# Each batch's projection, normalisation, routing and scatter beside the next batch's attention rounds

## The chip, the cores and the metric

One core of one Trainium2 chip runs the whole program in one launch. The metric is device time in microseconds (us). Engines that work beside each other: PE (TensorE, matmuls and turns by a matmul with the identity), DVE (VectorE), ACT (ScalarE), POOL (GpSimd) and SP (SyncE, which issues most of the DMAs). Each engine executes its own instructions in the order of the program and waits on semaphores.

## The reference

A transformer layer on x of 4 batches x 1024 tokens x 128, all in f32:

```python
x = x + attention(layernorm(x))     # 16 heads of 8; k and v through a latent of 64;
                                    # rotary embedding; masked by pages of 32 tokens; times wo
x = x + ffn(layernorm(x))

def ffn(xt):                        # 8 experts, 2 per token
    scores = softmax(xt @ gate_w.T)
    topk_w, topk_i = top_k(scores, 2)
    y = sum over the two: topk_w * ((silu(xt @ gate_k[e]) * (xt @ up_k[e])) @ down_k[e])
    shared = (silu(xt @ sh_gate) * (xt @ sh_up)) @ sh_down
    return y + shared
```

An expert's hidden width is 512, the shared one's 256.

## The kernel before, in words

Everything lies in SBUF with tokens on the 128 partitions (x_all: 32 tiles of 128 tokens). There are five stages.

First, normalisation and the projections for all batches, with the rotary embedding; q and k are split in three bf16 parts and go through DRAM.

Second, attention in rounds. A head group is 4 heads of one batch; there are 16 (NG), four per batch, and ten rounds (NR) for each, 160 in all (LAST). In loop rr PE turns out the scores of round rr + 1 (`score`, L1133), in turn with units of maxima for a later head group (`maxima`, L1096), then adds the values of round rr (`add_values`, L1147). Scores go to a ring of three PSUM banks (4, 5, 6) which ACT empties with Exp (`exps`, L687); the order of all things that pass the ring is written out ahead by `ring_numbers`, and the turns of the maxima (`turn_max`) pass it too, by the table EXTRAS. Units of maxima go through two pairs of banks (0 to 3) and are reduced by DVE (`take`, L873), which also divides the outputs (L883, L886). The minus maxima are split in three bf16 parts on POOL (`split`, L565 to L571) and go through DRAM into rows of q (SP, `max_rows`). A group's maxima are six rounds or more ahead of the scores that want them. In the same rounds SP loads the weights of the experts, and clears x_scr.

Third, for all four batches after the last round: attn is turned and multiplied by wo (`turn_attn`, L1192, L1203), DVE adds it to x and takes statistics (`project_out`, L901, L905), the moments and the root are taken for all 32 tiles at once, DVE normalises (`choose`, L924), PE turns (L1211) and multiplies by the gate (`route`, L1222), DVE finds the two experts (`top`, L936, L940). PE counts with a triangular matrix and a matrix of ones how many tokens of an expert come before each (L1239, L1240), DVE makes out of the counts a place for each token in x_scr, blocks of 128 of one expert behind each other, and POOL scatters the normalised rows there: 64 indirect DMAs of 128 rows (L595).

Fourth, beside the scatter, the shared expert for 8 chunks of 512 tokens: hidden (L1260), Silu (L747), product (L1014), down (L1252), addition (L1016).

Fifth, 71 blocks (NBLK): SP loads a block (L514), PE turns it, multiplies by gate and up weights of the block's expert (L1299, L1300), turns the product (L1278), multiplies by down (L1286), POOL scatters the output to y_scr (L611). At the end both outputs of each token are loaded (L522) and added to x (L1035, L1044).

## Time and profile before

| | us |
|---|---|
| median of 3 runs | 917.09 (915.66 to 917.33) |
| profiled execution | 916.69 |
| its span, first to last instruction | 914.8 |
| PE busy | 731.2 (80%) |
| DVE busy | 583.5 (64%) |
| ACT busy | 489.8 (54%) |
| POOL busy | 247.3 (27%) |

The page cuts the span into 40 slices of 22.9 us. Each digit is a busy share in tenths, PEclk the granted clock of PE in tenths of full speed:

```profile
PE   1875599999999999999987665890299999999970
DVE  5588799999999999999970677330044444444434
POOL 1585011101111111101110030777423333333330
PEclk9996599999999999999999956896599999999995
```

Counted from 1, the rounds are slices 5 to 22, the third and fourth stage slices 23 to 28, the blocks 29 to 39.

### The profile page before, as it was taken

Reading aid. Unit: us, or ns where it says so; the run is one execution under the profiler, and the core shown is the slowest. Engines: PE = TensorE matmul, PEld = TensorE weight load, DVE = VectorE, ACT = ScalarE, POOL = GpSimd, SP = SyncE. Lnnn points to the kernel's source line nnn. Section 1 sums busy time; section 2 is a strip of 40 time slices with the busy share of each in tenths; the row PEclk is TensorE's granted clock in tenths of the full one; section 3 lists DMA queues with packets and bytes.
Section 4 is the critical chain, followed back from the end, with each engine's and each line's share of the span. In section 5 each row is a group of like instructions: output and inputs, shape, how many; then the busy total and the mean of one; then the engine's idle time right before and its main releaser. Section 6 shows DMA issues by size and latency. Waiting matters only on the chain.

```text
span 914.8 us, 15209 instructions
## 1 busy us (share of the span) xinstructions
PE 731.2 (80%) x4993; PEld 356.6 (39%) x4993; DVE 583.5 (64%) x960; ACT 489.8 (54%) x1017; POOL 247.3 (27%) x392
## 2 busy tenths in 40 slices
PE   1875599999999999999987665890299999999970
PEld 0441122222322223222222564550066666666650
DVE  5588799999999999999970677330044444444434
ACT  3573288887878878878888322330033333333320
POOL 1585011101111111101110030777423333333330
PEclk9996599999999999999999956896599999999995
DMA  6135102222222211222211000111211111111109
GB/s 189 58 117 169 41 3 73 72 74 72 74 71 69 61 51 47 65 68 67 74 38 37 0 1 0 47 53 52 58 33 40 43 42 43 43 43 41 39 14 275
DMA packets 62850, 56.16 MB, mean 61 GB/s; under 512 B 8429, under 2 KB 54824, under 8 KB 62780
## 3 DMA queue, kind: packets, MB, share of 16 engines
q1 hardware_dynamic: 57580, 45.51, 18.3%
q0 software_dynamic: 4320, 8.47, 2.8%
q10 hardware_dynamic: 880, 1.28, 0.4%
q8 instruction: 41, 0.67, 0.3%
q14 instruction: 29, 0.24, 0.1%
HBM read 33.26 MB, written 22.48 MB: 61 GB/s over the span
## 4 chain that ended last, share of the span: by engine, by line
PE 57%; DVE 17%; POOL 6%; ACT 6%; issue 5%; DMA 5%; SPq 4%; DVEq 0%; ACTq 0%; POOLq 0%
PE ps L1147 12%; DVE mx L873 11%; PE ps L1133 7%; PE ps L1286 7%; PE ps L1299 7%; PE ps L1300 7%; POOL x_scr L595 6%; PE ps L1096 6%; ACT arena L687 4%; PE ps L1278 3%; SPq L443 2%; PE ps L1108 2%; DMA k_scr<-arena 2%; SPq L522 1%; PE ps L1222 1%
## 5 line engine op out<-in xcount | busy, mean ns | idle before, releaser
L873 DVE TENSOR_REDUCE mx<-ps 128x2 f32<-128x1024 f32 (+3 forms) x352 | 341.2, 1025 | 17.8 <-PE ps L1096 16.3
L687 ACT ACTIVATE arena<-ps 128x512 f32<-128x512 f32 x576 | 295.6, 606 | 38.6 <-PE ps L1133 37.0
L1133 PE MATMUL ps<-arena 51*128 51x512 bf16 (+4 forms) x768 | 181.1, 330 | 24.6 <-ACT arena L687 19.2
L1096 PE MATMUL ps<-arena 48*128 48x512 bf16 (+4 forms) x768 | 176.0, 345 | 21.2 <-DVE mx L873 16.0
L1147 PE MATMUL ps<-arena,v_all 128*9 128x512 f32 (+3 forms) x1536 | 155.1, 491 | 10.2 <-ACT arena L687 10.1
L1027 DVE TENSOR_TENSOR v_all<-v_all,ps 128x512 f32<-128x512 f32 x71 | 48.7, 686 | 119.9 <-PE ps L1300 119.9
L1133 PEld LDWEIGHTS ps<-arena 63*128 63x128 bf16 (+1 forms) x768 | 53.9, 94 | 148.5 <-ACT arena L687 98.8
L611 POOL DMA_INDIRECT y_scr<-v_all,idx_u x71 | 69.2, 975 | 149.4 <-ACT v_all L758 143.2
L565 POOL CAST m_part<-m_neg 16x128 bf16<-16x128 f32 x32 | 8.9, 280 | 346.3 <-ACT m_neg L702 346.3
L1022 DVE COPY v_all<-ps 128x512 f32<-128x512 f32 x71 | 49.1, 692 | 48.5 <-PE ps L1278 48.5
L765 ACT ACTIVATE v_all<-ps 128x512 f32<-128x512 f32 x71 | 42.4, 597 | 68.3 <-PE ps L1299 68.3
L1286 PEld LDWEIGHTS ps<-w_arena,v_all 128*128 128x128 f32 x568 | 69.1, 192 | 22.2 <-issue 22.2
L1286 PE MATMUL ps<-w_arena,v_all 128*128 x568 | 75.2, 276 | 1.7 <-DVE v_all L1022 1.7
L1299 PE MATMUL ps<-w_arena,arena 128*128 x142 | 74.1, 604 | 1.0 <-ACT arena L752 1.0
L595 POOL DMA_INDIRECT x_scr<-arena,place_u x64 | 62.5, 976 | 40.7 <-issue 40.7
L1300 PE MATMUL ps<-w_arena,arena 128*128 x142 | 73.4, 599 | 0.0
L1096 PEld LDWEIGHTS ps<-arena 63*128 63x128 bf16 (+1 forms) x768 | 50.0, 95 | 59.4 <-DVE mx L873 50.1
L752 ACT ACTIVATE arena<-ps 128x128 f32<-128x128 f32 x71 | 19.7, 277 | 67.0 <-PE ps L1273 67.0
L758 ACT ACTIVATE v_all<-ps,v_all 128x128 f32<-128x128 f32 x71 | 26.1, 367 | 47.3 <-PE ps L1286 47.3
L1147 PEld LDWEIGHTS ps<-arena,v_all 128*9 128x9 f32 x1536 | 26.2, 89 | 64.5 <-issue 38.4
L1273 PE MATMUL ps<-ident,v_all 128*128 128x128 f32 x71 | 19.7, 277 | 37.7 <-DMA v_all<-x_scr 37.7
L1278 PE MATMUL ps<-ident,v_all 128*128 128x128 f32 x284 | 42.6, 273 | 0.0
(148 smaller groups left out, 742.9 us busy)
## 6 DMA issues: line engine op xcount, KB each, us to landing
v_all<-x_scr SPq DMA_DIRECT2D x71, 65.0 KB, 1.8
arena<-y_scr SPq DMA_DIRECT2D x16, 256.0 KB, 5.1
x_scr<-zero_sb SPq DMA_DIRECT2D x5, 780.0 KB, 8.8
q_scr<-arena SPq DMA_DIRECT2D x8, 384.0 KB, 3.0
k_scr<-arena SPq DMA_DIRECT2D x8, 384.0 KB, 4.3
arena<-q_scr SPq DMA_DIRECT2D x32, 96.0 KB
arena<-k_scr SPq DMA_DIRECT2D x32, 96.0 KB
x_all<-in_L_attn_x_dram SPq DMA_DIRECT2D x4, 512.0 KB, 8.4
```

Of the source, the lines that this page charges most:

```text
L595: pool.indirect_dma_start(x_scr, bass.IndirectOffsetOnAxis(ap=place_u[i][:, t:t + 1], axis=0), rows[:, i * NT + t], None, bounds_check=PLA ...
L611: pool.indirect_dma_start(y_scr, bass.IndirectOffsetOnAxis(ap=idx_u[:, m % 4:m % 4 + 1], axis=0), yb[:, m % 2], None, bounds_check=TOP * B ...
L687: act.activation(prob[:, rr % 3, j:j + len(prs), 0:w], ps[4 + n % 3][:, 0:len(prs) * w].rearrange("p (j t) -> p j t", t=w), ACT.Exp, scale ...
L873: ins = dve.tensor_reduce(dst[:, :, r:r + n_r, qt % TC], two[:, :, at:at + n_r * w].rearrange("p h (a w) -> p h a w", w=w), AX.X, ALU.max)
L1022: dve.tensor_copy(b_act_t[:, m % 2], ps[5 + m % 2]).then_inc(s_bc, 1)
L1096: ins = pe.matmul(banks[:, 2 * (n % 2) + h, at:at + w], q_op[i % 3][HALF_ROWS * h:HALF_ROWS * h + rows, r, qt * P:qt * P + P], k_op[i % 3] ...
L1133: ins = pe.matmul(ps[4 + n % 3][:, a * w + at:a * w + at + sw], k_op[i % 3][HALF_ROWS * h:HALF_ROWS * h + rows, pr, kt * P:kt * P + P], q_ ...
L1147: ins = pe.matmul(o_ps[32 * j:32 * j + D + 1, W - w:W], v_all[:, i, kt, j * (D + 1):(j + 1) * (D + 1)], prob[:, rr % 3, j, at:at + w], sta ...
L1278: ins = pe.transpose(ps[5 + m % 2][:, c * P:c * P + P], b_act[:, m % 2, c * P:c * P + P], ident[:])
L1286: ins = pe.matmul(ps[7][:, 0:E], b_act_t[:, m % 2, c * P:c * P + P], wd_sb[:, e, c], start=(c == 0), stop=(c == F // P - 1))
L1299: pe.matmul(ps[1 + m % 2], xb_t[:, m % 2], wg_sb[:, e], start=True, stop=True).then_inc(s_bg, 1)
L1300: pe.matmul(ps[3 + m % 2], xb_t[:, m % 2], wu_sb[:, e], start=True, stop=True).then_inc(s_bu, 1)
```

## The change

The third stage is done batch by batch. The steps of batch b are put at fixed offsets from round 40 (b + 1), by four tables: BATCH_EXTRAS for what passes the ring (PE and then ACT), ACT_STEPS, DVE_STEPS and POOL_STEPS. Batches 0 to 2 are thus handled during the rounds of batches 1 to 3; batch 3's offsets lie behind the last round, and between its steps PE, ACT and DVE do the shared expert (PE_SHARED, ACT_SHARED, DVE_SHARED), chunk 0 and 1 at once, 2 to 7 behind the counts of batch 3. 

Who does what changes too. The product with wo is copied by ACT to SBUF and added to x by POOL. ACT normalises, straight into the rows that are scattered; POOL copies them once for the second expert. One copy of the turned rows is kept, in attn's memory. All that leaves PSUM does so by ACT over the ring.

For a place to be known before later batches are routed, each expert has a region of x_scr of 4096 + 128 rows; the counts of former batches (so_far) are added by a matmul. Only the 128 rows behind each region's last token are cleared, at the end (8 DMAs of SP, at rows that it reads from SBUF), and 7 blocks for unused ones. SP reads for each block its row from a table (b_row). The rows of batches 0 to 2 lie in the memory of the down weights, which are loaded when the scatters of batch 2 are done. The core of the diff:

```diff
+REGION = B * T + P
+UNUSED = NE * REGION
+X_ROWS = UNUSED + (NE - 1) * P
...
+BATCH_EXTRAS = ((0, "attn", 0), (1, "wo", 0), (2, "attn", 1), (3, "wo", 1), (10, "x", 0), (11, "x", 1), (13, "logit", 0),
+                (18, "place", 0))
+ACT_STEPS = ((9, "root", 0), (10, "norm", 0), (11, "norm", 1), (18, "exp", 0))
+DVE_STEPS = ((4, "stats", 0), (6, "stats", 1), (7, "moments", 0), (9, "shift", 0), (15, "top", 0), (16, "pick", 0),
+             (19, "weights", 0), (20, "places", 0))
+POOL_STEPS = ((3, "add", 0), (5, "add", 1), (11, "rows", 0), (12, "rows", 1)) + tuple((21 + k, "scatter", k) for k in range(TB))
+END = LAST + 30
+PE_SHARED = {LAST + 4: (("H", 0),), LAST + 14: (("H", 1), ("D", 0)), LAST + 19: tuple(
+    x for n in range(2, NCH) for x in (("H", n), ("D", n - 1))) + (("D", NCH - 1),)}
+ACT_SHARED = {LAST + 11: (0,), LAST + 15: (1,), LAST + 20: tuple(range(2, NCH))}
+DVE_SHARED = {LAST + 10: (("mul", 0),), LAST + 17: (("mul", 1), ("add", 0)), LAST + 21: tuple(
+    x for n in range(2, NCH) for x in (("mul", n), ("add", n - 1))) + (("add", NCH - 1),)}
...
+        rows = view(TOP * TB * ROW, (TOP * TB, ROW), start=2 * NE * F, of=w_arena)
+        rows = [rows, rows, rows, view(TOP * TB * ROW, (TOP * TB, ROW), start=0)]
         silu = view(2 * W, (2, W))
         act_t = view(2 * W, (2, W))
+        xn2_t = attn[:].rearrange("p (n t) e -> p n (t e)", t=TC)
...
+            sp.wait_ge(s_xs, 16 * TOP * TB * (B - 1))
+            for e in range(NE):
+                sp.dma_start(wd_sb[:, e], down_k[e].rearrange("(c p) d -> p c d", p=P)).then_inc(s_ew, 16)
+            sp.wait_ge(s_tr, 1)
+            for e in range(NE):
+                row = sp.value_load(tail_row[0:1, e:e + 1], min_val=0, max_val=UNUSED - P)
+                sp.dma_start(x_scr[bass.ds(row, P), :], zero_sb[:]).then_inc(s_tc, 16)
+            sp.wait_ge(s_be, 1)
+            sp.wait_ge(s_xz, 16)
+            sp.wait_ge(s_tc, 16 * NE)
             sp.wait_ge(s_xs, 16 * TOP * NT)
             for m in range(NBLK):
                 if m >= XB:
                     sp.wait_ge(s_by, m - XB + 1)
                     sp.wait_ge(s_bi, m - XB + 1)
-                sp.dma_start(xb[:, m % XB], x_scr[m * P:m * P + P, :]).then_inc(s_bl[m % XB], 16)
+                row = sp.value_load(b_row[0:1, m:m + 1], min_val=0, max_val=X_ROWS - P)
+                sp.dma_start(xb[:, m % XB], x_scr[bass.ds(row, P), :]).then_inc(s_bl[m % XB], 16)
...
+            def add(b, k):
+                n = 2 * b + k
+                pool.wait_ge(s_ex, AT[("wo", b, k)] + 1)
+                some = x_all[:, n * TC:n * TC + TC]
+                pool.tensor_tensor(some, y_sb[:, k].rearrange("p (t e) -> p t e", e=E), some, ALU.add).then_inc(s_x1, 1)
+            def second_rows(b, k):
+                n = 2 * b + k
+                if k == 0:
+                    pool.iota(rows[b][:, :, E].rearrange("p (i t) -> p i t", i=TOP), pattern=[[B * T, TOP], [P, TB]],
+                              base=b * T, channel_multiplier=1, allow_small_or_imprecise_dtypes=True).then_inc(s_ri, 1)
                 pool.wait_ge(s_xn2, n + 1)
-                if n == 0:
-                    pool.iota(rows[:, :, E], pattern=[[P, TOP * NT]], base=0, channel_multiplier=1,
-                              allow_small_or_imprecise_dtypes=True).then_inc(s_ri, 1)
-                src = xn2[:, n % 2].rearrange("p (t e) -> p t e", e=E)
-                pool.tensor_copy(rows[:, n * TC:n * TC + TC, 0:E], src)
-                pool.tensor_copy(rows[:, NT + n * TC:NT + n * TC + TC, 0:E], src).then_inc(s_xk, 1)
-
-
-            pool.wait_ge(s_xk, NCH)
-            pool.wait_ge(s_ri, 1)
-            pool.wait_ge(s_rw, 2)
-            pool.wait_ge(s_pl, 2)
-            pool.wait_ge(s_xz, 16 * N_CLEAR)
-            for t in range(NT):
+                pool.tensor_copy(rows[b][:, TB + k * TC:TB + k * TC + TC, 0:E],
+                                 rows[b][:, k * TC:k * TC + TC, 0:E]).then_inc(s_xk, 1)
+            def scatter(b, t):
+                if t == 0:
+                    pool.wait_ge(s_xk, 2 * b + 2)
+                    pool.wait_ge(s_ri, b + 1)
+                    pool.wait_ge(s_rw, b + 1)
+                    pool.wait_ge(s_pl, b + 1)
                 for i in range(TOP):
-                    pool.indirect_dma_start(x_scr, bass.IndirectOffsetOnAxis(ap=place_u[i][:, t:t + 1], axis=0),
-                                            rows[:, i * NT + t], None, bounds_check=PLACES - 1).then_inc(s_xs, 16)
+                    pool.indirect_dma_start(x_scr, bass.IndirectOffsetOnAxis(ap=place_u[:, i, t:t + 1], axis=0),
+                                            rows[b][:, i * TB + t], None, bounds_check=UNUSED - 1).then_inc(s_xs, 16)
+            for rr in range(-1, END):
+                for x in EXTRAS.get(rr, []):
+                    if x[0] == "max":
+                        split(*x[1:])
+                for kind, b, k in POOL_AT.get(rr, []):
+                    {"add": add, "rows": second_rows, "scatter": scatter}[kind](b, k)
...
+            def root(b, k):
+                part = slice(b * TB, b * TB + TB)
+                act.wait_ge(s_var, 3 + b)
+                act.activation(rstd[:, part], var[:, part], ACT.Sqrt).then_inc(s_a1, 1)
+            def normalise_rows(b, k):
+                act.wait_ge(s_mo, 3 + b)
+                if 1 <= b < B - 1:
+                    act.wait_ge(s_xs, 16 * TOP * TB * b)
+                for t in range(k * TC, k * TC + TC):
+                    a = b * TB + t
+                    ins = act.activation(rows[b][:, t, 0:E], x_all[:, a], ACT.Identity,
+                                         bias=shift[:, a:a + 1], scale=rstd[:, a:a + 1])
+                ins.then_inc(s_xn2, 1)
...
+                for kind, b, k in ACT_AT.get(rr, []):
+                    {"root": root, "norm": normalise_rows, "exp": exp_top}[kind](b, k)
+                for n in ACT_SHARED.get(rr, ()):
+                    shared_silu(n)
...
+            def weights(b, k):
+                dve.wait_ge(s_ev, b + 1)
+                chain(dve.tensor_reduce(e_sum[:], top_va[:], AX.X, ALU.add))
+                chain(dve.reciprocal(e_sum[:], e_sum[:]))
+                if 1 <= b < B - 1:
+                    dve.wait_ge(s_xs, 16 * TOP * TB * b)
+                dve.tensor_tensor(rows[b][:, :, E + 1].rearrange("p (i t) -> p i t", i=TOP),
+                                  top_va[:, :, 0:TOP].rearrange("p t i -> p i t"),
+                                  e_sum[:].unsqueeze(1).to_broadcast([P, TOP, TB]), ALU.mult).then_inc(s_rw, 1)
+            def places(b, k):
+                dve.wait_ge(s_ex, AT[("place", b, 0)] + 1)
+                chain(dve.tensor_tensor(place[:], cnt[:, 0:TB * NE].rearrange("p (t e) -> p t e", e=NE),
+                                        region[:].unsqueeze(1).to_broadcast([P, TB, NE]), ALU.add))
+                chain(dve.tensor_tensor(pick[:], pick[:], place[:].unsqueeze(1).to_broadcast([P, TOP, TB, NE]), ALU.mult))
+                chain(dve.tensor_reduce(place_f[:], pick[:], AX.X, ALU.add))
+                if b >= 1:
+                    dve.wait_ge(s_xs, 16 * TOP * TB * b)
+                dve.tensor_copy(place_u[:], place_f[:]).then_inc(s_pl, 1)
+                if b == B - 1:
+                    block_tables()
...
+                elif kind == "logit":
+                    pe.wait_ge(s_ex, AT[("x", b, 1)] + 1)
+                    for t in range(TB):
+                        ins = pe.matmul(bank[:, t * NE:t * NE + NE],
+                                        xn2_t[:, 2 * b + t // TC, t % TC * P:t % TC * P + P], gw_t[:],
+                                        start=True, stop=True)
+                elif kind == "place":
+                    pe.wait_ge(s_pk, b + 1)
+                    pe.matmul(bank[:, 0:TB * NE], before_sb[:], picked[:].rearrange("p t e -> p (t e)"),
+                              start=True, stop=False, skip_group_check=True)
+                    pe.matmul(bank[:, 0:TB * NE], ones_sb[:], so_far[:, b].unsqueeze(1).to_broadcast([P, TB, NE]),
+                              start=False, stop=False, skip_group_check=True)
+                    for t in range(TB - 1):
+                        ins = pe.matmul(bank[:, (t + 1) * NE:TB * NE], ones_sb[:],
+                                        picked[:, t].unsqueeze(1).to_broadcast([P, TB - 1 - t, NE]),
+                                        start=False, stop=(b < B - 1 and t == TB - 2), skip_group_check=True)
+                    if b == B - 1:
+                        ins = pe.matmul(bank[:, TB * NE:(TB + 1) * NE], ones_sb[:], so_far[:, B],
+                                        start=False, stop=True, skip_group_check=True)
+                ins.then_inc(s_sc, 1)
...
+            for rr in range(LAST, END):
+                for x in EXTRAS.get(rr, []):
+                    fill(*x)
+                for kind, n in PE_SHARED.get(rr, ()):
+                    {"H": shared_hidden, "D": shared_down}[kind](n)
```

## Rows read from the trace of the kernel before

**Rows 1.** Windows of the whole core: stretch, busy time per engine, granted clock, DMA share:

```profile
core 0: us, PE busy (x) PEld busy (x) DVE busy (x) ACT busy (x) POOL busy (x), PEclk, DMA share, GB/s
446.30:471.00 24.70, 22.60 (x205) 7.22 (x202) 22.55 (x28) 20.00 (x41) 2.78 (x8) 1.00 0.18 43
471.00:506.00 35.00, 28.33 (x235) 7.94 (x232) 6.01 (x11) 28.21 (x56) 1.39 (x4) 1.00 0.11 25
504.70:657.50 152.80, 82.78 (x393) 61.44 (x394) 66.33 (x257) 36.98 (x53) 72.44 (x82) 0.73 0.09 29
657.50:889.40 231.90, 227.88 (x1207) 153.93 (x1207) 97.77 (x142) 88.14 (x213) 82.18 (x142) 0.99 0.15 39
889.40:914.80 25.40, 0.00 (x0) 0.00 (x0) 10.35 (x16) 0.00 (x0) 0.96 (x1) 0.55 0.90 248
520.00:555.00 35.00, 21.64 (x104) 20.79 (x104) 25.52 (x137) 10.39 (x19) 9.90 (x17) 0.55 0.00 1
```

**Rows 2.** Groups by line, 223.9 to 248.6: busy, mean ns, idle before, releaser:

```profile
L873 DVE TENSOR_REDUCE mx<-ps 128x2 f32<-128x1024 f32 (+3 forms) x22 | 21.4, 1026 | 0.7 <-PE ps L1096 0.6
L687 ACT ACTIVATE arena<-ps 128x512 f32<-128x512 f32 x37 | 19.1, 606 | 2.8 <-PE ps L1133 2.7
```

**Rows 3.** Timeline of the middle: start, duration, engine, what, idle before:

```profile
504.74 0.60 ACT L695 ACTIVATE o_sb<-ps 128x512 f32<-128x512 f32 x1 [1.17 <-PE ps L1147]
...
506.44 0.29 DVE L886 TENSOR_TENSOR attn<-ps,o_rec 128x128 f32<-128x128 f32 x1
...
572.46 1.17 POOL L595 DMA_INDIRECT x_scr<-arena,place_u  x1 [21.54 <-issue]
...
653.14 0.97 POOL L595 DMA_INDIRECT x_scr<-arena,place_u  x1 [0.30 <-issue]
655.44 3.67 SPq L514 DMA_DIRECT2D v_all<-x_scr  x8
...
657.50 0.45 PE L1273 MATMUL ps<-ident,v_all 128*128 128x128 f32 x1 [37.66 <-DMA v_all<-x_scr]
```

**Rows 4.** Groups by line and shape, 500 to 660:

```profile
L1222 PE MATMUL ps<-gw_t,arena 128*128 128x8 f32 x64 | 13.7, 346 | 0.0
L1203 PE MATMUL ps<-wo_sb,arena 128*128 128x128 f32 x64 | 8.9, 282 | 2.5 <-DVE x_all L901 2.2 <-ACT arena L722 0.2
L905 DVE BATCH_NORM_STATS2 st<-x_all x32 | 7.9, 294 | 2.0 <-DVE x_all L901 2.0
L1192 PE MATMUL ps<-ident,attn 128*128 128x128 f32 x32 | 4.7, 274 | 0.3 <-DVE gw_t L895 0.3
L722 ACT ACTIVATE arena<-ps 128x512 f32<-128x512 f32 x8 | 4.7, 596 | 8.9 <-PE ps L1192 8.9
L940 DVE FIND_INDEX8 top_i<-top_v,logit 128x8 uint32<-128x8 f32 x32 | 4.4, 160 | 0.0
L936 DVE MAX8 top_v<-logit 128x8 f32<-128x8 f32 x32 | 2.7, 154 | 0.6
L979 DVE TENSOR_TENSOR upto<-upto 128x128 f32<-128x128 f32 x1 | 0.3, 291 | 0.0
L811 DVE TENSOR_TENSOR mean<-st 128x32 f32<-128x32 f32 x1 | 0.2, 215 | 0.0
```

**Rows 5.** Groups by line, 20 to 100, an addition of 128 x 512 on POOL:

```profile
L554 POOL TENSOR_TENSOR w_arena<-w_arena 128x512 f32<-128x512 f32 x16 | 22.9, 1434 | 30.6 <-DVE w_arena L856 30.4
```

**Rows 6.** Timeline of ACT in the first stage, a table load and four normalisations:

```profile
12.29 1.28 ACT L650 ACT_TABLE_LOAD   x1
13.58 0.21 ACT L650 ACTIVATE rstd<-var 128x8 f32<-128x8 f32 x1
...
38.60 1.65 ACT L630 ACTIVATE w_arena<-x_all,shift,rstd 128x128 f32<-128x128 f32 x4
```

**Rows 7.** Timeline of PE, one chunk of the shared expert:

```profile
577.46 3.79 PE L1260 MATMUL ps<-arena,w_arena 128*128 x8
581.09 1.09 PE L1252 MATMUL ps<-w_arena,arena 128*128 128x128 f32 x8
```

**Rows 8.** The line of SP's block loads, duration of an issue in ns:

```profile
L514 SPq DMA_DIRECT2D v_all<-x_scr x71: 319/320/439, 655.4 to 864.8; - x71
```

462 lines of the change are left out of this document (201 added, 261 removed).

## The prediction

> **What bounds the kernel now.** The windows come first [rows 1]: they cut the span into the attention rounds (to about 505 us), a middle stretch of 152.8 us, the loop over 71 expert blocks (231.9 us) and the end (25.4 us). In the rounds the windows show three engines close together: per head group of 24.70 us PE is busy 22.60, DVE 22.55, ACT 20.00. Nothing has much room: 2.1, 2.15 and 4.7 us of idle time per group. Once the maxima are over (471 to 506) DVE falls to 6 of 35 us and a round shrinks. The costliest groups of one such head group [rows 2] show who waits: the maximum reductions have 0.7 us of idle time before them in 24.7 us, so DVE is the engine that waits least, and PE follows it. Three quarters of the PE clock is all that the middle is granted (0.73), and none of its engines is busy for more than 83 of 153 us: it is a stretch of waits. The timeline says for what [rows 3]: attention ends at 506.73, the first scatter of tokens starts at 572.46 and the last at 653.14, then a block is loaded at 655.44 and used at 657.50. So 506.7 to 572.5 is projection, normalisation and routing of all four batches, one after another; then 64 indirect DMAs follow at a spacing of (653.14 - 572.46) / 63 = 1.281 us, which is 82 us; the shared expert is beside them and over by 621. The block loop is PE's: 227.88 of 231.90 us.
>
> **What is removed from the middle.** Three of four batches' projection, normalisation, routing and scatter go into the attention rounds of the next batch, the last stays. I walk the last batch with durations of the rows. I keep the times of this trace.
> - 504.74 to 506.73: copy of the last output, turn, division, as now [rows 3].
> - Two turns of attn (0.6 each), two copies (0.60), two projections of 1.1 (eight instructions at 0.14 a group, weight load and all) [rows 4]; the second needs ACT's copies in order. The second projected half is copied out at about 511.8. The addition to x is now POOL's: the nearest row is POOL's tensor_tensor of the same size, 1.43 in the mean [rows 5]; 513.2. Statistics of the half 1.0, moments six steps of 0.24, root 0.25, reciprocal and shift 0.45: 516.3.
> - Normalising is now ACT's, four instructions in 1.65 us [rows 6]. First half 517.9, turned and copied 519.9, second half 521.5. Then ACT loads the Silu table (1.28) and does two Silus for chunk 0 before it copies the second turned half: 524.5. Logits: 16 instructions at 0.215 (this row is at a clock of about half) 3.4: 528. Copy, maxima, indices, subtraction 2.4: 530.7. Choice of experts 1.3: 532.
> - PE did hidden 0 in the wait after the second projection (4 us there, free), and after the logits does hidden 1 (3.6 to 4.9) and down 0 (2.2): about 535. Then the counts: ten matmuls of at most 64 columns, about 3 us: 538. Copy and places 1.4: 539.7.
> - From there two things run side by side. POOL scatters 16 x 1.281 = 20.5, landing 2.3: 562.5, and the block is loaded by 566. PE has hidden 2 to 7 (6 x 3.6) and down 1 to 7 (7 x 2.2), 37 us: 575 to 577 with the waits at both ends [rows 7]: 3.79 us and twice 1.09 are the rows of one chunk, and the present loop takes 6.0 us per chunk, so PE hardly waits in it. Later is PE. So the block loop starts at about 578, against 657.50.
> The gain is 657.5 - 578 = 79.5 us. Bounds: PE at half clock longer than I let it be costs up to 8 us; hidden and down without their waits give 4 back. The scatter has 10 us of room before it is late.
>
> **What is added to the rounds.** Per batch, for three batches:
> - DVE: 8 statistics 2.0, moments 1.4, shift 0.45, top 2.1, choice 1.2, weights 0.65, places 1.1 [rows 4]; the 32-column form is 0.21 and the 128-column form 0.29, and the new tensors have 8 to 128 columns. Sum 8.9 us.
> - PE: turns of attn and of x 4 x 0.6, projection 2.2, logits about 2.2 at full clock, counts of 18 instructions about 2.1. Sum 8.9 us.
> - ACT: six copies of 0.5, eight normalisations 3.2, root 0.2 with two table loads 2.57, small copies and Exp 0.7. Sum 9.5 us.
> - POOL: two additions, two row copies, iota, 16 scatters: 24 us of a batch's 98.8, on an engine busy for 2.8 of 24.7. The scatter stands ahead of the split of the minus maxima: 12 of 16 scatters (15.4 us, 6.2 rounds) are before the split of offset 27, and start at offset 20.5. They end about when that split is due, and its rows are wanted six rounds (14.8 us) after it, of which split and two small DMAs take about 8. Free.
> - SP: eight loads of down weights go behind the scatter of batch 2, five of six clears of x_scr go. Neither is late.
>
> How much of it is exposed? The budget of a batch is four groups, 98.8 us, with 8.6 us of idle time on DVE and 8.4 on PE. DVE is the engine that waits least, so its 8.9 us count fully at the places where it has no gap. PE's 8.9 stand after the values of a round, where DVE has at most one unit left: the first 0.2 to 0.3 us of each of the eight steps is covered, and after a DVE step PE has run ahead by up to a unit, which covers the steps at 10 and 11. I leave 4 to 5 us of them. ACT's root with its two loads, then both halves of the normalisation and two copies, are 7.0 us inside offsets 9 to 12, where ACT has 4 x 0.47 of room: 5 us, of which DVE's shift and PE's turn hide inside. Added up that is 18 to 19, less what the gaps at the turns of the outputs take (1 us per group, twice or three times hit). I take 16 us per batch, 48 for three. Ends, from these rows: 9 (only the engine that is short pays) and 24 (every step but ACT's slack).
>
> The page shows that a table load is 1.28 us and that the Sqrt after it starts 0.01 us after its end, no drain in between [rows 6]. The Trainium skill, "ScalarE: Activation LUTs", What ACT_TABLE_LOAD costs, says that every switch of set costs the 1283 ns of the load and another 1380 ns of drain. By that the two switches would be 5.3 us per batch and not 2.6, and the rounds 8 us longer in all. The trace has no such gap, so I go by the trace.
>
> **Blocks and end.** The same 71 blocks. SP now loads a row number for each from SBUF before its DMA. SP's issue is 0.32 us of a period of 231.9 / 71 = 3.27 [rows 8], eight buffers deep; the load of a register is not in the trace on SP. Between 0 and 1.5 us a block it costs nothing; above 2.9 it would set the pace. I take nothing. Block tables of DVE and the eight clears of region tails (SP, after 539) lie under PE's shared expert. The scattered output, the last loads and the two additions stay.
>
> **Sum.** The profiled execution took 916.69 us (span 914.8). 916.7 - 79.5 + 48 = 885.2. The median of the three runs is 0.4 us above the profiled one, so 885.5.
>
> **Rivals.**
> 1. The rounds hide more: only the engine that is short pays, or less, 5 to 12 us per batch. Idle time of 8 us per batch on each of DVE and PE speaks for it, and that the steps are spread over 25 offsets. Against it: the gaps are mostly where the engines wait for each other. Time 916.7 - 79.5 + 3 x 9 = 864. Chance 0.26.
> 2. The last batch is slower than walked: PE sees the low clock through hidden 1, down 0 and the counts, and the seven waits between engines each cost more. In this trace the clock was 0.55 in 520 to 555 [rows 1], where PE waited often. Then the loop starts at 590 and the time is 897. Chance 0.12.
> 3. The other side: the rounds go in lockstep. Each added bank of the ring of three is one that the scores do not get, so each step of any engine stops the other two: 8.9 + 8.9 + 9.5 = 27.3 us per batch, 82 in three: 919. It decides from 79.5 / 3 = 26.5 us per batch. For it: three engines with under 5 us idle in 24.7. Against: ACT's room of 4.7 us, and the copies for two turns are already in the ring today. Chance 0.05.
> 4. SP's register loads set the block loop: at 3.7 us a block, 0.45 x 71 = 32 more, 917. Against: PE's own register load each block is hidden now. Chance 0.03.
> The forecast has the rest, 0.54, with its own range of 873 to 899.
>
> **Numbers.** About 0.2% is what a measurement of this kernel can tell from no change (the three runs lie within 0.18%). Faster by more than that: forecast and rivals 1 and 2, 0.92; same 0.01; slower, the upper halves of 3 and 4, 0.07. The range leaves out rival 3 and 4 and the lowest part of 1: 860 to 903.
>
> **What would show it.** The timeline of the changed kernel: rounds of batches 1 to 3 with a group period up from 24.70 to about 28.7 us on average, rounds of batch 0 at 24.70; two table loads near offset 9 of each batch with a wait of PE's values for ACT's exps behind them; scatters of three batches before 505 + 48; sixteen after the end of the rounds; the first block's turn 73 us after the last output's copy, released by PE's own shared expert and not by a DMA; 3.2 us a block after it. I am wrong if the period of a group stays below 27 (rival 1) or passes 31, or if the first block waits for a DMA, or if blocks take more than 3.3 us.

## The result, and the profile after

The changed kernel takes 892.49 us in the median of 4 runs (889.47 to 896.83); the kernel before, run beside it, 916.46 (915.66 to 917.33). The ratio is 0.974, with a 95% interval of 0.970 to 0.978: 2.6% faster. The forecast was 885 with an own range of 873 to 899. The profiled execution took 892.04, its span is 890.2, and 24.6 us less than the span before is what has to be explained. All traces here and below are of one execution of their kernel; the four executions of the changed kernel lie 7.4 us apart.

First the page of the changed kernel: the busy times and three rows of its 40 slices.

```profile
span 890.2 us, 15454 instructions
...
PE 735.9 (83%) x5063; PEld 355.2 (40%) x5063; DVE 569.9 (64%) x961; ACT 506.8 (57%) x1064; POOL 254.3 (29%) x395
...
PE   1884499999878998889987888589899999999970
...
DVE  5588789998878988688977770262344444444434
...
PEclk9997599999999999999999999888999999999995
```

Against the kernel before, the stretch with waits between rounds and blocks has shrunk to some three slices (the 26th to 28th, where PEclk reads 8 and PE 5, 8 and 9). The windows give it in microseconds, cut at the same events as [rows 1]: copy of the last output, first block's turn, end of the blocks:

```profile
core 0: us, PE busy (x) PEld busy (x) DVE busy (x) ACT busy (x) POOL busy (x), PEclk, DMA share, GB/s
504.70:559.96 55.26, 45.60 (x396) 14.64 (x390) 23.81 (x37) 41.47 (x82) 19.27 (x27) 1.00 0.20 60
559.96:634.81 74.85, 59.72 (x264) 38.81 (x264) 29.85 (x97) 22.65 (x39) 20.18 (x23) 0.86 0.10 29
634.81:864.70 229.89, 225.77 (x1207) 153.13 (x1207) 97.88 (x142) 88.33 (x213) 82.43 (x140) 1.00 0.14 38
```

The rounds still ran when the kernel before had finished them: its last output's copy starts at 504.74 [rows 3], here at 559.96. So the 24.6 us are a sum of four terms:

| stretch | before | after | difference | predicted |
|---|---|---|---|---|
| start to the last output's copy | 504.74 | 559.96 | +55.2 | +48 |
| to the first block's turn | 152.76 | 74.85 | -77.9 | -79.5 |
| blocks | 231.9 | 229.9 | -2.0 | 0 |
| end | 25.4 | 25.5 | +0.1 | 0 |

The middle did what was forecast. The rounds cost 7 us more than forecast, and that is the miss. Where in the rounds it is can be read from the copies of the outputs, which are in the same places in both kernels. This is how far the changed kernel fell behind between two of them, per batch, by the offset in rounds from the batch's end:

| batch whose steps these are | 0 to 3 | 3 to 10 | 10 to 13 | 13 to 20 | 20 to 23 | after | sum |
|---|---|---|---|---|---|---|---|
| 0 | 1.57 | 4.56 | 4.08 | 6.77 | 1.31 | 0.0 | 18.3 |
| 1 | 1.57 | 5.32 | 3.07 | 7.03 | 2.12 | 0.0 | 19.1 |
| 2 | 1.57 | 4.57 | 4.07 | 6.80 | 1.32 | 0.0 | 18.3 |

The rounds of batch 0, which carry no such steps, are unchanged within 0.5 us. From offset 23 on, where only POOL's scatters are left, the delay is 0.0: scatters beside rounds cost nothing. The costliest groups of the page (line, engine, operation, tiles, count | busy, mean ns | idle before, releaser) show who pays. The first line is the kernel before, the others the changed one:

```profile
L873 DVE TENSOR_REDUCE mx<-ps 128x2 f32<-128x1024 f32 (+3 forms) x352 | 341.2, 1025 | 17.8 <-PE ps L1096 16.3
...
L942 DVE TENSOR_REDUCE mx<-ps 128x2 f32<-128x1024 f32 (+3 forms) x352 | 341.9, 1024 | 52.3 <-PE ps L1144 51.7
L731 ACT ACTIVATE arena<-ps 128x512 f32<-128x512 f32 x576 | 299.6, 604 | 39.2 <-PE ps L1248 36.5
L1248 PE MATMUL ps<-arena 51*128 51x512 bf16 (+4 forms) x768 | 183.5, 335 | 33.1 <-ACT arena L731 25.6
L1144 PE MATMUL ps<-arena 48*128 48x512 bf16 (+4 forms) x768 | 174.1, 349 | 37.9 <-DVE mx L942 32.7
```

DVE's maxima had 17.8 us of idle time before them in the whole of the old kernel and have 52.3 now, and what ends it is PE: where DVE is not itself held by a step, it waits for PE, which waits for ACT's exps or DVE's maxima.

How that looks at the root. Timeline of the changed kernel, steps of batch 0 at offset 9 (start, duration, engine, what, idle before):

```profile
236.15 1.28 ACT L776 ACT_TABLE_LOAD   x1
...
237.44 0.21 ACT L776 ACTIVATE rstd<-var 128x8 f32<-128x8 f32 x1
...
237.67 1.28 ACT L731 ACT_TABLE_LOAD   x1
...
238.96 1.57 ACT L731 ACTIVATE arena<-ps 128x512 f32<-128x512 f32 x3
...
239.61 0.39 PE L1248 MATMUL ps<-arena 63*128 63x512 bf16 x1 [0.76 <-ACT arena L731]
```

Two loads of 1.28 us and the root between them, and PE's scores held for 0.76 us until an exp has emptied a bank. At offset 11 it is the normalisation, four instructions in 1.64 us ahead of the exps:

```profile
245.39 1.64 ACT L784 ACTIVATE w_arena<-x_all,shift,rstd 128x128 f32<-128x128 f32 x4
...
247.56 0.33 PE L1248 MATMUL ps<-arena 63*128 63x384 bf16 x1 [1.62 <-ACT arena L731]
...
248.02 1.23 DVE L942 TENSOR_REDUCE mx<-ps 128x2 f32<-128x1024 f32 x1 [1.31 <-PE ps L1144]
```

ACT is late by 1.64, PE waits 1.62 for it, DVE 1.31 for PE. Right behind it PE's granted clock leaves the 1.00 that it still had in 242 to 246 (the granted clock is the first of the last three columns):

```profile
246.00:250.00 4.00, 2.44 (x17) 1.06 (x19) 1.93 (x2) 2.96 (x7) 1.67 (x4) 0.74 0.58 173
250.00:254.00 4.00, 3.33 (x30) 0.79 (x29) 3.00 (x3) 3.42 (x7) 0.00 (x0) 0.83 0.12 45
```

A mean of 0.74 and 0.83 is the level of 1.2 GHz for part of each window and 2.4 GHz for the rest: (0.26 + 0.17) x 4 / 0.5 = 3.4 us at the lower level in all. I call this a dip. In the steps of batch 1 the same dip comes one wait earlier, behind the table loads (353.24 to 356.04) and another 0.76 us of PE:

```profile
358.00:362.00 4.00, 3.79 (x31) 1.22 (x23) 1.95 (x5) 3.11 (x8) 0.00 (x0) 0.68 0.19 76
```

That is the middle row of the table: 5.32 instead of 4.56 in the stretch 3 to 10, and 3.07 instead of 4.08 in 10 to 13. The clock falls twice more beside the steps of batch 1, and not there in batches 0 and 2:

```profile
384.00:388.00 4.00, 4.00 (x28) 1.51 (x25) 3.86 (x7) 2.47 (x7) 1.27 (x4) 0.57 0.00 0
401.00:405.00 4.00, 3.78 (x25) 0.74 (x25) 2.76 (x3) 2.14 (x6) 3.09 (x4) 0.57 0.59 182
```

They fall in or at the end of the stretches 13 to 20 (7.03 instead of 6.77) and 20 to 23 (2.12 instead of 1.31). So a stretch with a dip is 0.3 to 1.0 us longer than the same stretch without one. Taking each stretch where it has no dip, a batch costs 1.57 + 4.56 + 3.07 + 6.77 + 1.31 = 17.3 us in all three; the dips make it 18.3 with one and 19.1 with three.

### The profile page after: what moved, and what is told of

Its sections match the earlier page's. It is cut to its first block, busy times and chain, and to the rows that moved or that the text cites. A ratio compares the mean times of both kernels' runs of the same rounds, so it can differ in the third digit from the quotient of the medians.

```text
span 890.2 us, 15454 instructions
## 1 busy us (share of the span) xinstructions
PE 735.9 (83%) x5063; PEld 355.2 (40%) x5063; DVE 569.9 (64%) x961; ACT 506.8 (57%) x1064; POOL 254.3 (29%) x395
## 3 DMA queue, kind: packets, MB, share of 16 engines
q10 hardware_dynamic: 880, 1.28, 0.4%
## 4 chain that ended last, share of the span: by engine, by line
PE 61%; DVE 17%; ACT 10%; DMA 4%; SPq 4%; issue 3%; POOL 0%; ACTq 0%; DVEq 0%; POOLq 0%
PE ps L1262 12%; DVE mx L942 12%; PE ps L1325 7%; PE ps L1339 7%; PE ps L1340 7%; PE ps L1248 7%; ACT arena L731 5%; PE ps L1144 4%; PE ps L1317 3%; PE ps L1222 3%; SPq L469 2%; PE ps L1156 2%; DMA k_scr<-arena 2%; PE ps L1231 1%; SPq L557 1%
## 5 line engine op out<-in xcount | busy, mean ns | idle before, releaser
L942 DVE TENSOR_REDUCE mx<-ps 128x2 f32<-128x1024 f32 (+3 forms) x352 | 341.9, 1024 | 52.3 <-PE ps L1144 51.7
L731 ACT ACTIVATE arena<-ps 128x512 f32<-128x512 f32 x576 | 299.6, 604 | 39.2 <-PE ps L1248 36.5
L1248 PE MATMUL ps<-arena 51*128 51x512 bf16 (+4 forms) x768 | 183.5, 335 | 33.1 <-ACT arena L731 25.6
L1144 PE MATMUL ps<-arena 48*128 48x512 bf16 (+4 forms) x768 | 174.1, 349 | 37.9 <-DVE mx L942 32.7
L1262 PE MATMUL ps<-arena,v_all 128*9 128x512 f32 (+3 forms) x1536 | 157.8, 499 | 9.8 <-ACT arena L731 9.7
L1248 PEld LDWEIGHTS ps<-arena 63*128 63x128 bf16 (+1 forms) x768 | 53.3, 95 | 153.2 <-ACT arena L731 102.3
L1144 PEld LDWEIGHTS ps<-arena 63*128 63x128 bf16 (+1 forms) x768 | 47.9, 95 | 79.1 <-DVE mx L942 70.0
L1339 PE MATMUL ps<-w_arena,arena 128*128 x142 | 73.0, 596 | 1.1 <-ACT arena L825 1.1
L1340 PE MATMUL ps<-w_arena,arena 128*128 x142 | 72.5, 592 | 0.0
L632 POOL DMA_INDIRECT x_scr<-w_arena,place_u x48 | 47.4, 988 | 16.7 <-issue 14.8
L1317 PE MATMUL ps<-ident,v_all 128*128 128x128 f32 x284 | 42.6, 273 | 0.0
L1340 PEld LDWEIGHTS ps<-w_arena,arena 128*128 128x128 f32 x142 | 27.0, 190 | 33.9 <-issue 33.9
L825 ACT ACTIVATE arena<-ps 128x128 f32<-128x128 f32 x71 | 19.8, 279 | 31.7 <-PE ps L1312 31.7
```

Source lines behind the costliest of these rows:

```text
L731: act.activation(prob[:, rr % 3, j:j + len(prs), 0:w], ps[4 + n % 3][:, 0:len(prs) * w].rearrange("p (j t) -> p j t", t=w), ACT.Exp, scale ...
L942: ins = dve.tensor_reduce(dst[:, :, r:r + n_r, qt % TC], two[:, :, at:at + n_r * w].rearrange("p h (a w) -> p h a w", w=w), AX.X, ALU.max)
L1144: ins = pe.matmul(banks[:, 2 * (n % 2) + h, at:at + w], q_op[i % 3][HALF_ROWS * h:HALF_ROWS * h + rows, r, qt * P:qt * P + P], k_op[i % 3] ...
L1248: ins = pe.matmul(ps[4 + n % 3][:, a * w + at:a * w + at + sw], k_op[i % 3][HALF_ROWS * h:HALF_ROWS * h + rows, pr, kt * P:kt * P + P], q_ ...
L1262: ins = pe.matmul(o_ps[32 * j:32 * j + D + 1, W - w:W], v_all[:, i, kt, j * (D + 1):(j + 1) * (D + 1)], prob[:, rr % 3, j, at:at + w], sta ...
L1317: ins = pe.transpose(ps[5 + m % 2][:, c * P:c * P + P], b_act[:, m % 2, c * P:c * P + P], ident[:])
```

## The experiments

Twelve kernels beside the changed one; each ratio is against the kernel before, run beside it. "Rounds" is the delay up to the last output's copy over the kernel before, "tail" runs from there to the first block's turn; in the changed kernel they are 55.2 and 74.9. Both are read from one trace per kernel. "A batch" is the delay from its offset 0 to 40, read from the same copies as the table above. Where batches are named, it is the batch whose steps they are.

| label | ratio (95% interval) | median us | rounds | tail |
|---|---|---|---|---|
| changed kernel | 0.974 (0.970 to 0.978) | 892.5 | 55.2 | 74.9 |
| e1_tables | 0.968 (0.967 to 0.970) | 885.7 | 55.0 | 68.9 |
| e3_dupdve | 0.981 (0.979 to 0.983) | 897.4 | 60.6 | 74.9 |
| e4_duppe | 0.985 (0.983 to 0.987) | 901.4 | 65.5 | 74.2 |
| e5_dupact | 0.983 (0.981 to 0.985) | 899.1 | 63.0 | 74.8 |
| e6_poolnorm | 0.989 (0.987 to 0.991) | 904.2 | 65.6 | 75.0 |
| e2_newton | 0.976 (0.975 to 0.978) | 893.0 | 52.3 | 78.9 |
| e7_late | 0.979 (0.977 to 0.981) | 894.6 | 58.7 | 73.4 |
| e8_poolnorm2 | 0.959 (0.957 to 0.961) | 877.4 | 41.5 | 75.0 |
| e12_turns | 0.968 (0.965 to 0.971) | 887.9 | 52.5 | 73.6 |
| e9_both | 0.952 (0.950 to 0.955) | 872.8 | 43.1 | 68.7 |
| e10_counts | 0.948 (0.946 to 0.951) | 868.5 | 40.9 | 66.2 |
| e11_all | 0.942 (0.939 to 0.944) | 862.1 | 32.1 | 67.3 |

### The block tables in the tail

The forecast let the block tables lie under PE's shared expert. The timeline of the changed kernel says otherwise:

```profile
593.00 0.15 DVE L1023 TENSOR_TENSOR tail_row<-cnt,region 1x8 int32<-1x8 f32 x1
...
599.56 1.27 DVE L1050 TENSOR_TENSOR arena<-arena,ps 128x512 f32<-128x512 f32 x2
600.28 6.70 PE L1222 MATMUL ps<-attn,w_arena 128*128 128x512 f32 x8 [3.26 <-DVE arena L1050]
```

From 593.0 to 599.6 DVE works at tables that no one wants before the blocks, the product of a shared chunk stands behind them in DVE's order, and PE waits 3.26 us for it; its clock is then 0.50 (600 to 606), and the next eight products of the hidden layer take 6.70 us, where the chunk behind them takes 3.70. The experiment cuts the tables into five pieces, one behind the additions of each of five later chunks.

```diff
-    x for n in range(2, NCH) for x in (("mul", n), ("add", n - 1))) + (("add", NCH - 1),)}
+    x for n in range(2, NCH) for x in (("mul", n), ("add", n - 1)) + ((("tables", n),) if n < 7 else ())) + (("add", NCH - 1),)}
...
-                    block_tables()
+                    dve.tensor_tensor(tail_row[:], cnt[0:1, TB * NE:TB * NE + NE], region[0:1], ALU.add).then_inc(s_tr, 1)
```

> The changed kernel, with DVE's block tables cut in five pieces, one behind each of the shared chunks 2 to 6, where they stood in one piece of 6.6 us ahead of the product of chunk 2; the rows of the region tails stay where they are. Theory: the block in one piece makes PE wait 3.26 us for the product of chunk 2 and then brings the slow hidden matmul of 6.70 instead of 3.70 us, so the tail behind the rounds gets 6 us shorter, from 74.9 to about 69, and the whole 886. Rival, that of the prediction: the tables lie under PE's shared expert and cost nothing; the piecewise form changes nothing (within 1 us).

The tail fell from 74.85 to 68.94 us. The 5.9 us are about the wait of 3.26 and the 3.0 us that the low clock behind it added to the eight products; that they are near the 6.6 us of the tables themselves is chance. In the same place of its timeline PE has no such wait, and seven of those products take 3.27 us:

```profile
596.25 0.69 DVE L1056 TENSOR_TENSOR arena<-arena,ps 128x512 f32<-128x512 f32 x1 [3.09 <-PE ps L1237]
...
596.99 3.27 PE L1228 MATMUL ps<-attn,w_arena 128*128 128x512 f32 x7
```

So this cost, set to nothing in the forecast, was 5.9 us. That the tail still came out near the forecast means that something else was walked 4.3 us too long (73.3 against 68.9).

### How much of each engine's work in the rounds is hidden

Three kernels each do one kind of work of batches 0 to 2 twice. DVE's statistics (1.74 us more a batch):

```diff
+                    if b < B - 1:
+                        dve.bn_stats(st_x[:, a], x_all[:, a])
```

> The changed kernel, with every statistics instruction of batches 0 to 2 done twice (the second result goes to a tile that nobody reads): 8 more DVE instructions per batch at offsets 4 and 6, 1.74 us by the trace of the changed kernel (0.87 per four). Theory (DVE is the engine that waits least, its work counts fully): the rounds of each of batches 1 to 3 get 1.7 us longer, 5 us in all. Rival (the gaps beside other engines' work take it): under 0.6 us per batch, under 2 in all.

The delay grew from 18.3, 19.1, 18.3 to 20.2, 20.3, 21.0, which is 5.7 in all or 1.9 a batch, and the stretch 3 to 10 has 5.5 of the 5.7. But each batch also got a dip that the changed kernel doesn't have at that place, in batch 0 this one:

```profile
230.00:234.00 4.00, 3.75 (x21) 0.59 (x17) 3.97 (x14) 1.79 (x4) 0.00 (x0) 0.64 0.02 4
```

In the one batch whose stretch 3 to 10 has a dip in both kernels (batch 1) it grew by 0.8 us, in the other two by 1.9 and 2.7. So the 1.74 us cost 0.8 to 2.7, and how much of that is DVE's work and how much the clock isn't separated. The idle time did not take it all, as the rival had it (under 0.6 a batch). PE's logit products (16 more, 1.9 us at full clock):

```diff
-                    for t in range(TB):
+                    for t in list(range(TB)) * (2 if b < B - 1 else 1):
```

> The changed kernel, with the logit matmuls of batches 0 to 2 done twice: 16 more PE instructions per batch at offset 13, about 2 us at full clock. Theory: PE's extra work is covered for 0.3 us only, so each batch gets 1.7 us longer, 5 in all. Rival (PE has run ahead of DVE and has 8.4 us idle per batch): under 0.6 us per batch.

The stretch 13 to 20 grew by 4.8, 3.9 and 2.7 us: more than the work. The windows and the timeline of this kernel show why:

```profile
254.00:259.00 5.00, 5.00 (x43) 4.55 (x35) 1.39 (x3) 0.57 (x2) 0.00 (x0) 0.85 0.01 2
259.00:264.00 5.00, 5.00 (x27) 1.53 (x26) 1.89 (x2) 2.44 (x6) 0.00 (x0) 0.50 0.00 0
```

```profile
254.95 4.55 PE L1197 MATMUL ps<-gw_t,attn 128*128 128x8 f32 x32
...
260.40 1.89 PE L1262 MATMUL ps<-arena,v_all 128*9 128x512 f32 x8
260.54 1.23 DVE L942 TENSOR_REDUCE mx<-ps 128x2 f32<-128x1024 f32 x1 [4.80 <-PE ps L1144]
```

Within the 32 products of 8 columns in a row (4.55 us) the granted clock begins to fall (0.85); it is 0.50, 1.2 GHz, for the whole next window, and the values' eight products take 1.89 us where they take 1.04 at 2.4 GHz. DVE waits 4.80 us. ACT's normalisations, 18 of 24 twice (3.3 us more for batches 0 and 1, 0.8 for batch 2):

```diff
+                    if a < 18:
+                        act.activation(rows_x[:, a], x_all[:, a], ACT.Identity,
+                                       bias=shift[:, a:a + 1], scale=rstd[:, a:a + 1])
```

> The changed kernel, with 18 of the 24 normalisations of batches 0 to 2 done twice by ACT (the second result goes to a tile that nobody reads; 8, 8 and 2 of them per batch): 3.3 us more on ACT at offsets 10 and 11 in batches 0 and 1, 0.8 in batch 2. Theory: what ACT does there stands ahead of Exps that PE waits for: batch 0 and 1 get 2.5 to 3.3 us longer each. Rival (ACT has 18.8 us idle in four groups): under 1 us each.

In the stretch 10 to 13, where these instructions stand, batches 0 and 1 cost 7.84 and 7.30, against 4.08 in a batch of the changed kernel whose dip is at the same place: 3.8 and 3.2 more for 3.3 us of work. In batch 2, with 0.8 us more, the batch's sum grew from 18.3 to 20.0. Here too the clock has a part, since the dip lasts twice as long as in the changed kernel (granted clocks of 0.85, 0.50 and 0.80 in the three windows of 4 us from 246 on, (0.15 + 0.50 + 0.20) x 4 / 0.5 = 6.8 us at the lower level against 3.4); the middle one:

```profile
250.00:254.00 4.00, 3.48 (x21) 1.21 (x21) 1.23 (x1) 2.72 (x6) 0.62 (x1) 0.50 0.08 31
```

So most of ACT's added work is paid there too, although ACT is the engine with the most idle time in a group (4.7 us) [rows 1].

### ACT's steps taken to POOL

If a step costs what it holds up, it should cost nothing on an engine that no round waits for. First the normalisation alone, on POOL, at the offsets at which POOL copies the rows (11 and 12):

```diff
+                if b < B - 1:
+                    if k == 0:
+                        pool.wait_ge(s_mo, 3 + b)
+                    for t in range(k * TC, k * TC + TC):
...
+                        ins = pool.tensor_scalar(rows[b][:, t, 0:E], x_all[:, a], rstd[:, a:a + 1], shift[:, a:a + 1],
+                                                 ALU.mult, ALU.add)
```

> The changed kernel, with the normalisation of batches 0 to 2 done by POOL, straight ahead of its copy of the rows, and not by ACT (batch 3 as before). It takes 2 x 1.64 us out of ACT's queue at offsets 10 and 11. Theory: both stand ahead of the Exps of the next round, PE waits 1.62 us for one of them and DVE 1.3 and 1.8 us for PE's maxima; without them the stretch between offset 10 and 13, 4.07 us longer than in the kernel before, loses about 3 us per batch, 9 in all: about 883. Rival: PE waits in its own order for the normalised rows, and POOL is slower at them (four instructions of 0.3 to 0.5 us plus its own copy of 0.6), so the wait only changes its name: within 2 us of the changed kernel, or slower.

It was slower, by 10 us in the rounds: the theory (883 us) failed and the rival, that the wait only changes its name, was right. The timeline shows the wait that took the place of the one removed:

```profile
245.50 1.73 POOL L628 TENSOR_SCALAR w_arena<-x_all,rstd,shift 128x128 f32<-128x128 f32 x4
...
247.37 0.63 PE L1202 MATMUL ps<-ident,w_arena 128*128 128x128 f32 x4 [3.96 <-POOL w_arena L628]
...
```

POOL's work is as short as ACT's (1.73 against 1.64 us), but it stands behind the split of the minus maxima in POOL's order, and PE has the turn of the rows next in its own: 3.96 us. The second version moves POOL's part two rounds earlier and everything from the turn on two rounds later:

```diff
+            if b < B - 1:
+                o += {"rows": -2, "x": 2, "logit": 2, "top": 2, "pick": 2, "place": 2, "exp": 2, "weights": 2,
+                      "places": 2, "scatter": 2}.get(kind, 0)
```

> As e6_poolnorm (POOL normalises batches 0 to 2), but at offsets 9 and 10, and PE turns the rows two rounds later (12 and 13), with all steps behind it two later too. In e6 PE waited 3.96 us for POOL's rows, since they stood two rounds behind the shift and PE's turn did not. Theory: with the turn out of the way of that wait neither ACT's Exps nor PE's turn is late: the offsets 10 to 13, 4.07 us longer than before in the changed kernel and 6.3 to 7.2 in e6, are down to about 1.5: 3 us per batch less than the changed kernel, about 883. Rival: the cost is in the turns and ring copies themselves: within 2 us of the changed kernel.

Now the stretch 10 to 13 costs 0.0 in all three batches, and a batch 14.3 us instead of 18.3 to 19.1, 4 to 5 less where 3 were expected. This edit has two parts, so the shift alone was run, with ACT still normalising:

> The changed kernel, with PE's turns of the normalised rows and every step behind them two rounds later in batches 0 to 2; ACT still normalises at offsets 10 and 11. It is e8_poolnorm2 without POOL. Theory (both halves of the normalisation stand ahead of Exps that PE waits for, and PE's turn waits for them in its own order; either alone leaves a wait): the turn no longer waits, but ACT's 3.3 us are still ahead of the Exps of rounds 11 and 12: about half of e8's gain, 1 to 2.5 us per batch, 885 to 889. Rival A (only PE's wait for the rows counts): all of e8's gain, 4 us per batch, 880. Rival B (only ACT's place counts): no gain.

18.0, 17.3 and 17.2 a batch: the shift alone gives 0.3 to 1.8. ACT's normalisation, still there, costs 2.7 to 2.9 us in the stretch 10 to 13, and the move to POOL gives the other 3 to 3.7. It gives them only together with the shift and two rounds earlier: without both (e6_poolnorm) it lost 10 us.

The root next: one multiply-add and four Newton steps on POOL, for all four batches, in place of ACT's Sqrt with its two table loads and DVE's reciprocal.

```diff
-ACT_STEPS = ((9, "root", 0), (10, "norm", 0), (11, "norm", 1), (18, "exp", 0))
+ACT_STEPS = ((10, "norm", 0), (11, "norm", 1), (18, "exp", 0))
...
+                for n in range(4):
+                    pstep(pool.tensor_tensor(nr[:, 0], rstd[:, part], rstd[:, part], ALU.mult))
+                    pstep(pool.tensor_tensor(nr[:, 0], nr[:, 0], var[:, part], ALU.mult))
+                    pstep(pool.tensor_scalar(nr[:, 0], nr[:, 0], -0.5, 1.5, ALU.mult, ALU.add))
```

> The changed kernel, with the inverse root of the variance made by POOL in four Newton steps on 128 x 8 (17 small instructions at offset 7, some 6 us on an idle engine) for all four batches, so that ACT loads no Sqrt table and no Exp table behind it and DVE needs no reciprocal. Theory: 2.57 us of table loads and 0.2 of the root stand ahead of the Exps of round 10, in a stretch (offsets 3 to 10) that is 4.56 us longer than before; the statistics account for about 1.7 of it; the loads for 2 to 2.5. The rounds lose 6 to 7.5 us in three batches; the tail gains or loses under 2: about 884. Rival: DVE's shift now waits for POOL (6 us from the moments at offset 7 to the shift at offset 9, 4.9 us later), and the wait takes the loads' place: within 2 us of the changed kernel.

The stretch 3 to 10 is 3.63 to 3.65 in all three batches, where it was 4.56 without a dip and 5.32 with one. So two table loads and the root, 2.8 us of ACT, had cost 0.9 there, not the 2 to 2.5 expected. Over whole batches the sums are 19.1, 17.4 and 17.3: batch 0 lost more behind offset 20 (3.6 us against 1.3) than it gained, beside a clock of 0.51 and 0.64 in 282 to 290. The tail grew by 4.0, since there the chain of 17 short POOL operations (about 5 us) is on the path. A net of nothing against the changed kernel, where 884 us was expected.

### A place where DVE is idle

After the maxima DVE is busy for 6 of 35 us [rows 1]. The steps of batch 2 from the root on were put 12 rounds later, into the rounds without maxima:

```diff
+            o += 12 if b == 2 and kind not in ("attn", "wo", "add", "stats", "moments") else 0
```

> The changed kernel, with all steps of batch 2 from the root to the scatter put 12 rounds later, so that its choice of experts, counts, weights and places come at rounds 147 to 152, where no maxima are left and DVE is busy for 6 of 35 us. Batches 0, 1 and 3 stay. Theory (DVE is the short engine until round 147): the 5.3 us of DVE's four steps cost nothing there, PE's counts are half hidden: batch 2 loses 5 to 7 of its 18.3 us, about 887. Rival: from round 148 ACT is the engine without room (28.2 of 35 us) and PE's steps and the ring's copies are paid as before: batch 2 gains under 2 us.

Batch 2 cost 23.1 us instead of 18.3, the opposite of what I held. The windows of this kernel:

```profile
510.00:515.00 5.00, 4.55 (x28) 1.47 (x26) 2.03 (x2) 3.41 (x9) 0.00 (x0) 0.53 0.00 0
545.00:550.00 5.00, 4.33 (x28) 0.75 (x20) 0.00 (x0) 3.04 (x6) 3.78 (x5) 0.50 0.16 55
```

The steps fall on the idle DVE, but the granted clock is at or near 0.50 in these windows (and 1.00 in others between them, such as 515 to 525), so PE is busy for 4.3 to 4.6 of 5 us and doing half as much; the same stretch of the changed kernel has 1.00 throughout. An idle engine beside a step is not enough: PE and ACT have the more work in these rounds (28 of 35 us each [rows 1]). I did not separate how much of the 4.8 us is the clock and how much the step's own wait.

### Together

e9_both is e8 and e1 in one kernel:

> e8_poolnorm2 and e1_tables together. The one is in the rounds, the other in the tail behind them. Theory: the gains add, 12 to 13.7 us (e8) and 5.9 (e1): tail 69, 871 to 872. Rival: the clock of PE in the tail depends on what came before, and one of the gains shrinks by 2 or more.

872.8 us, a batch 14.3 in the rounds as in e8_poolnorm2 and a tail of 68.7 as in e1_tables: the two add up. (The rounds' sum is 43.1 and not 41.5 because of the stretch ahead of the first step, which moves by 1 to 2 us between kernels.) e10_counts adds a cheaper count: POOL sums the picks before each tile, and PE needs two products in place of nine, and DVE two instructions fewer.

```diff
+                for t in range(TB):
+                    pool.wait_ge(s_cb, n + t + 1)
+                    pool.tensor_tensor(base[:, t + 1], base[:, t], picked[:, t], ALU.add).then_inc(s_cb, 1)
...
-                    for t in range(TB - 1):
-                        ins = pe.matmul(bank[:, (t + 1) * NE:TB * NE], ones_sb[:],
-                                        picked[:, t].unsqueeze(1).to_broadcast([P, TB - 1 - t, NE]),
```

> e9_both, and in all four batches the count of tokens before each tile is summed by POOL (nine small instructions on an idle engine), so that PE needs two matmuls (four instructions) where it did nine (18 instructions, 2.3 us), and DVE two instructions less (0.5 us). Theory (what PE and DVE do at these offsets is paid nearly in full): 1.8 to 2.3 us per batch in the rounds and about 1.8 in the tail, 7 us in all: about 865. Rival (the rounds have idle time enough for these, the cost is the waits around them): under 2 us in all.

4.2 us instead of the 7 expected. The stretch 20 to 23 fell from about 2 us to 0.39, but 3 to 10, where nothing was changed, rose from 4.6 to 5.5. The clock explains that. In this kernel:

```profile
238.00:242.00 4.00, 3.00 (x22) 0.91 (x24) 2.88 (x6) 2.50 (x5) 0.39 (x1) 0.69 0.18 62
...
239.39 0.51 PE L1273 MATMUL ps<-arena 63*128 63x512 bf16 x1 [0.77 <-ACT arena L756]
...
239.84 1.90 PE L1287 MATMUL ps<-arena,v_all 128*9 128x384 f32 x16
```

and in e9_both, at the same step:

```profile
238.00:242.00 4.00, 2.66 (x31) 1.03 (x31) 3.53 (x6) 3.44 (x7) 0.00 (x0) 1.00 0.20 41
...
240.31 0.39 PE L1269 MATMUL ps<-arena 63*128 63x512 bf16 x1 [0.76 <-ACT arena L744]
240.63 1.05 PE L1283 MATMUL ps<-arena,v_all 128*9 128x384 f32 x16
```

PE waited 0.76 or 0.77 us for an exp behind the table load in both. In one its clock fell and 16 products took 1.90 us, in the other 1.05. If the dip hangs on that wait, its removal must now give more than the 0.9 us of e2_newton. e11_all takes the Newton root for batches 0 to 2 and leaves ACT's Sqrt in the tail, where POOL's chain would be on the path:

> e10_counts, and POOL makes the inverse root of batches 0 to 2 by Newton steps (batch 3's is ACT's as before, since there POOL's chain stood on the way of the tail, 4 us in e2_newton). Theory: the two table loads per batch go out of ACT's queue: 1 us per batch as in e2_newton, 3 us: about 862. Rival: the wait of POOL's normalisation for the root takes its place: no gain or a loss of 1 to 2.

The rounds fell by 8.8 us; a batch by 3.1, 3.1 and 1.6 in place of the 1 expected. Of the 3.1 us, 1.9 are in the stretch 3 to 10 and 1.2 in 13 to 20, where e10_counts had a second dip (0.75 and 0.82 in 258 to 266). The granted clock is now 1.00 in every window of 4 us from 118 to 518, so all three batches' steps are free of dips. Batch 2 gained less because 1.52 us came back behind its steps, in the last rounds, where the clock is 0.59 in 522 to 526. The expected 862 was met by luck: e10_counts had stayed 3.5 us short of its own forecast, and this step gave 6.4 us where 3 were expected. 862.1 us, ratio 0.942 (0.939 to 0.944): the fastest of all, 3.4% under the changed kernel. DVE's maxima have 33.3 us of idle time before them here instead of 52.3.

## Why the forecast held, and where it did not

**The number.** 892.5 against 885.5: the rounds came out 7 us longer than forecast, the tail 1.6 longer, the blocks 2.0 shorter. A group's period beside the steps is 29.3 us (28.7 forecast), inside the bounds of 27 and 31.

**Sign, size, place: right.** The first block's turn comes 74.85 us after the last output's copy, walked as 73; it is released by the shared expert's last addition and not by a DMA:

```profile
634.81 0.34 PE L1312 MATMUL ps<-ident,v_all 128*128 128x128 f32 x1 [0.78 <-DVE x_all L1055]
```

Its last scatter was issued at 613.5, and the blocks' loads followed at 616.6, 18 us ahead of need (walked: 10 of room). Blocks took 3.24 us.

**The rounds, 16 us a batch: mis-sized, measured 18.3 to 19.1.** Two terms of the sum are off. The first is its last step, "less what the gaps at the turns of the outputs take (1 us per group, twice or three times hit)": from 18 to 19 it took 2 to 3 us off, and the stretches without a dip add up to 17.3, which leaves 1 to 2 for all gaps. The second is a term that the sum did not have: it priced PE at full clock, and the dips add 1.0 us in batches 0 and 2 and 1.8 in batch 1. That the items ahead of the last step give what was measured is in part luck, with the clock filling the place of what the gaps took.

The doublings agree that there is little room at three of the places: 1.74 us of DVE cost 0.8 to 2.7, 3.3 us of ACT 3.2 to 3.8, 1.9 us of PE 2.7 to 4.8, the clock included each time. Across engines much is hidden all the same: the forecast's sum of all the work is 27.3 us a batch, of which 17.3 is paid. Inside the sum the split was less good than its total. ACT's part was put at 5 us "inside offsets 9 to 12"; 10 to 13 measures 4.1, of which 1.0 is a dip and 2.7 to 2.9 ACT's normalisation (e12_turns), and the loads and the root add 0.9. The first turn and projection, 1.8 us of PE, cost 1.57 (0 to 3). PE's and DVE's steps of 13 to 20 alone are 6.8: logits 1.9, maxima and indices 1.9, choice 1.2 and counts 2.3 add up to 7.3.

**"Block tables of DVE ... lie under PE's shared expert": wrong, 5.9 us** (e1_tables). They were priced by PE's total, not by what stands behind them in DVE's order.

**The walk of the last batch: right in sum by two errors.** The counts were done 31.7 us after the last output's copy (walked 33.3), places 33.1 (walked 35.0). With the tables taken away the tail is 68.9, 4.3 below the walk. So the start was walked some 2 us too long, and the rest of the 4.3 must lie in the shared expert. With the tables' 5.9 us the two errors nearly cancel, which is luck.

**Table loads: right.** The Sqrt starts 0.01 us after its load, the exp 0.01 us after the second. The Trainium skill, "ScalarE: Activation LUTs", What ACT_TABLE_LOAD costs, adds about 1380 ns of drain to each switch. Here no row has it, neither ahead of a load nor behind it, so the measurement decides against it. What the forecast had not seen is that a dip can follow the wait behind them: with the loads and the dips both gone, a batch is 3.1 us shorter in e11_all.

**Rivals.** Rival 1 (5 to 12 us a batch) is out: 18.3 to 19.1 were measured. Rival 2 (a low clock in the tail) is half there: the clock was 0.64 in 570 to 578 and 0.50 in 600 to 606, but the walk had allowed for the first, and the second came from the tables. Rival 3 (lockstep, 27.3) overstated it: 17.3 without the dips. That a step of one engine makes the other two wait is what the timelines and doublings show; that 10 us of the 27.3 are missing because steps of different engines lie beside each other is argued, not shown. Rival 4 is out: SP's load of a register is 0.03 and 0.04 us, its issue 0.34, and blocks got 2.0 us shorter in all.

**The blocks' 2.0 us** are a clock effect too. In the kernel before (first line), PE came out of a wait of 37.66 us [rows 3] at 1.2 GHz; the changed kernel (second line) has the full clock in the first 8 us of its blocks and does 21 instructions instead of 15 there. By the fourth block's first turn (9.90 and 7.86 us after the first block's) the 2.0 us are gained:

```profile
657.50:665.50 8.00, 6.99 (x15) 2.95 (x15) 1.05 (x2) 2.02 (x5) 0.30 (x2) 0.65 0.22 51
...
634.81:642.81 8.00, 6.91 (x21) 3.21 (x22) 1.98 (x3) 2.62 (x6) 0.00 (x0) 1.00 0.00 0
```

**Open.** What decides whether the clock dips behind a given wait: the dips are shown, and what they cost, but no run varies the wait alone. The doublings change work and clock together, so the share of either in what they cost is open. And the early place of POOL's part in e8_poolnorm2 was not tried without the later turns.
